# A first list of expert steps from the first nine token pairs, and the final list made between the first steps

## The diff under test

A fourth class of tiles heads the list: those that are already full after nine pairs. Two lists are made. The first comes out of the counts of nine pairs, during the token stage, and serves the first 16 steps (at least 16 tiles are full by then, whatever the routing). The final list is made between steps 0 and 3 and serves the steps from 16 on. The first steps wait for the scatters of nine pairs alone, and for the ring to be free. The sixteen blank tails are issued at steps 3 and 4 by ScalarE and at 10 and 11 by SP. All loads of `w1` are SP's. The list's products move from `row_bank[1]` and `small` to `mine_bank`.

```diff
-CUTS = (9, 17); KINDS = len(CUTS) + 1
+CUTS = (9, 17); KINDS = len(CUTS) + 2
+FULL_STEPS = 16
...
 sync:
             sp.wait_ge(a_used, take())
-            sp.wait_ge(tails_known, 1)
-            for e in (0, 1, 4, 5):
-                blank_tail(sp, e)
...
-            for b in range(3):
-                sp.wait_ge(tok_scattered[b], 16 * sum(2 * tok_shape(i)[1] for i in range(b, PAIRS, 3)))
+            for b in range(3):
+                sp.wait_ge(tok_scattered[b], 16 * sum(2 * tok_shape(i)[1] for i in range(b, CUTS[0], 3)))
             for s in range(STEPS):
-                if s % TG == 0 and s < X:
-                    sp.wait_ge(tails_blank[s // TG], 16 * TG)
-                if s in (4, 6):
-                    for e in (2 * s, 2 * s + 1):
+                if s in (10, 11):
+                    sp.wait_ge(tails_known, 1)
+                    for e in range(4 * (s - 10), 4 * (s - 10) + 4):
                         blank_tail(sp, e)
+                if s == FULL_STEPS:
+                    sp.wait_ge(steps_ready, 2)
+                    sp.wait_ge(spare_blank, 16)
...                                       # and all scatters and all tails
-                if s == 1:
-                    load_w1(sp, s, e)
                 if s >= 4:
                     sp.wait_ge(up_done, s - 3)
-                    load_w1(sp, s, e)
+                load_w1(sp, s, e)
 scalar:
             for i in range(PAIRS + 2):
                 if i == PAIRS:
                     tok_keep_turned(i - 1)
+                if i == PAIRS + 1:
+                    keep_xs(0)
...
-            for e in (2, 3, 6, 7):
-                blank_tail(act, e)
             act.wait_ge(steps_ready, 1)
-            load_w1(act, 0, expert_of(act, 0))
-            keep_xs(0)
...                                       # w1 of steps 2 and 3 likewise
             for s in range(STEPS):
                 if s + 1 < STEPS:
                     keep_h(s + 1)
                 if s + 2 < STEPS:
                     keep_xs(s + 2)
-                if s in (0, 1):
-                    for e in (10 + 4 * s, 11 + 4 * s):
+                if s in (3, 4):
+                    act.wait_ge(tails_known, 1)
+                    for e in range(4 * s - 4, 4 * s):
                         blank_tail(act, e)
 vector:
             for i in range(PAIRS + 1):
+                if i == CUTS[0] + 4:
+                    tiles_of(0)
+                if i == CUTS[0] + 7:
+                    find_steps(0)
+                if i == CUTS[0] + 10:
+                    keep_steps(0)
                 ...
             for s in range(STEPS):
                 ...                       # the step's result is kept
+                if s < 3:
+                    dve.drain()
+                    (tiles_of, find_steps, keep_steps)[s](1)
 tensor:
             for i in range(PAIRS + 2):
                 ...                       # sums, turns, gates and ranks of the pairs
+                if i == CUTS[0] + 2:
+                    count(0)
+                if i == CUTS[0] + 5:
+                    cumulate(0)
+                if i == CUTS[0] + 8:
+                    turn_steps(0)
-            rank(PAIRS - 1)               # and the counts, the sums and the turned list
...
             turn_xs(0)
             up(0)
             turn_xs(1)
+            rank(PAIRS - 1)
             for s in range(STEPS):
+                if 1 <= s <= 3:
+                    (count, cumulate, turn_steps)[s - 1](1)
                 if s + 1 < STEPS:
                     up(s + 1)
```

More of the change, by code:

```diff
@@ L151 @@
 CUTS = (9, 17)
-KINDS = len(CUTS) + 1
+KINDS = len(CUTS) + 2
 XB = KINDS * X
@@ L181, in plan_early @@
     return begins, groups, seen
+FULL_STEPS = 16
+assert 2 * sum(LASTR if v == W - 1 else P for v in tiles_until(CUTS[0])) - X * (P - 1) > (FULL_STEPS - 1) * P
 EBS, EGS, SEEN = plan_early()
@@ L356, in build @@
         step_cmp, step_lin, step_exp = (used[:, SCRATCH + k * XB:SCRATCH + (k + 1) * XB] for k in range(3))
-        assert P + 2 * XB <= 2 * P and SCRATCH + 3 * XB <= COLS
+        first_row = used[0:1, SCRATCH + 3 * XB:SCRATCH + 3 * XB + 2 * P].bitcast(I32)
+        assert P + 2 * XB <= 2 * P and SCRATCH + 3 * XB + 2 * P <= COLS
         step_row = used[0:1, 2 * P:4 * P].bitcast(I32)
@@ L374, in build @@
         counts = sb("counts", [P, XB])
+        up_to = sb("up_to", [XB, 1])
+        least = sb("least", [XB, 1])
         slot_base = sb("slot_base", [P, X])
@@ L474, in build @@
         tok_raised = sem("tok_raised")
+        counts_kept = sem("counts_kept")
         counted = sem("counted")
@@ L560, in expert_of @@
         def expert_of(eng, s):
-            return eng.value_load(step_row[0:1, P + s:P + s + 1], min_val=0, max_val=X - 1)
+            row = first_row if s < FULL_STEPS else step_row
+            return eng.value_load(row[0:1, P + s:P + s + 1], min_val=0, max_val=X - 1)
         def load_w1(eng, s, e):
@@ L661, in _, with slot_and_expert @@
                     sp.dma_start(w2_sb[:, e * FH:(e + 2) * FH, :], w2[e:e + 2].rearrange("e (k p) d -> p (e k) d", p=P)).then_inc(w2_in, 16)
-            sp.wait_ge(a_used, take())
-            sp.wait_ge(tails_known, 1)
-            for e in (0, 1, 4, 5):
-                blank_tail(sp, e)
[L669 to L674, removed]
-            for b in range(3):
-                sp.wait_ge(tok_scattered[b], 16 * sum(2 * tok_shape(i)[1] for i in range(b, PAIRS, 3)))
+            sp.wait_ge(steps_ready, 1)
+            def slot_and_expert(s):
+                row = first_row if s < FULL_STEPS else step_row
+                return sp.value_load(row[0:1, s:s + 1], min_val=0, max_val=NSLOT - P), expert_of(sp, s)
+            first_step = slot_and_expert(0)
+            for b in range(3):
+                sp.wait_ge(tok_scattered[b], 16 * sum(2 * tok_shape(i)[1] for i in range(b, CUTS[0], 3)))
+            sp.wait_ge(a_used, take())
             for s in range(STEPS):
-                if s % TG == 0 and s < X:
-                    sp.wait_ge(tails_blank[s // TG], 16 * TG)
-                if s in (4, 6):
-                    for e in (2 * s, 2 * s + 1):
+                if s in (10, 11):
+                    sp.wait_ge(tails_known, 1)
+                    for e in range(4 * (s - 10), 4 * (s - 10) + 4):
                         blank_tail(sp, e)
+                if s == FULL_STEPS:
+                    sp.wait_ge(steps_ready, 2)
+                    sp.wait_ge(spare_blank, 16)
+                    for b in range(3):
+                        sp.wait_ge(tok_scattered[b], 16 * sum(2 * tok_shape(i)[1] for i in range(b, PAIRS, 3)))
+                    for t in tails_blank:
+                        sp.wait_ge(t, 16 * TG)
                 at, e = slot_and_expert(s) if s else first_step
@@ L880, in tok_keep_turned, with keep_xs, keep_h, early_store @@
                 act.copy(tT[i % 2][:, 0:2 * n, 0:r], turn[:, :].rearrange("p (k t) -> p k t", t=P)[:, 0:2 * n, 0:r]).then_inc(tT_kept, 1)
+            def keep_xs(s):
+                act.wait_ge(xs_turned, s + 1)
+                wait(act, up_done, s - 1)
+                act.copy(xsT[s % 2], turn[:, 0:D].rearrange("p (k t) -> p k t", t=P)).then_inc(xs_kept, 1)
+            def keep_h(s):
+                if s == FULL_STEPS:
+                    act.wait_ge(steps_ready, 2)
+                e = expert_of(act, s)
+                act.wait_ge(up_done, s + 1)
+                wait(act, down_done, s - 1)
+                for c in range(FH):
+                    last = act.activation(hT[s % 2][:, c, :], row_bank[(s + 1) % 2][:, c * P:(c + 1) * P], ACT.Relu,
+                                          bias=b1_sb[:, bass.ds(e * FH + c, 1)])
+                last.then_inc(h_kept, 1)
+            def early_store(g):
+                act.wait_ge(out_ready, g + 1)
+                act.dma_start(rows_of(out, EGS[g][0], EG), e_a[g % 2]).then_inc(early_stored[g % 2], 16)
             act.wait_ge(row_kept, W)
@@ L894, in _ @@
                     tok_norm(i)
[L897 to L915, removed]
-            for e in (2, 3, 6, 7):
-                blank_tail(act, e)
             act.wait_ge(steps_ready, 1)
-            load_w1(act, 0, expert_of(act, 0))
-            keep_xs(0)
-            act.wait_ge(xs_in[1], 16)
-            load_w1(act, 2, expert_of(act, 2))
             keep_h(0)
-            load_w1(act, 3, expert_of(act, 3))
             keep_xs(1)
@@ L1111, in _ @@
             dve.memset(bin_step[:], 1.0)
+            dve.memset(up_to[:], (P - 1.0) / P - 0.498)
+            dve.memset(least[:], 1.0)
             dve.drain()
@@ L1114, in _ @@
             dve.tensor_tensor(class_m[:, XB:2 * XB - 1], class_m[:, XB:2 * XB - 1], class_t[:, 0:XB - 1], ALU.add)
+            dve.memset(up_to[0:X, :], -0.498)
+            dve.memset(least[0:X, :], 0.0)
             dve.memset(bin_step[:, 0:XB - X].rearrange("p (k e) -> p k e", e=X)[:, :, X - 1:X], 1.0 - X)
@@ L1219, in tok_choose @@
                 dve.drain()
-                if i in CUTS:
```

(75 more changed lines are left out.)

## The program it belongs to

```python
gate_logits = x @ gate_w + gate_b                       # x: 6250 x 256, normalised; 16 experts
topk_vals, topk_idx = jax.lax.top_k(gate_logits, 2)
topk_w = jax.nn.softmax(topk_vals, axis=-1)
h = jax.nn.relu(jnp.einsum('bsh,ehf->bsef', x, w1) + b1)          # 256 -> 512
expert_out = jnp.einsum('bsef,efh->bseh', h, w2) + b2             # 512 -> 256
moe = jnp.sum(topk_w[..., None] * sel, axis=2)          # sel: the two chosen experts' outputs
y = x + moe                                             # then a layer norm with gamma and beta
```

## Where the time went without the edit

| what | value |
|---|---|
| median of 3 runs | 2974.16 us (2973.25 to 2974.43) |
| the profiled execution's own time | 2970.52 us |
| its span | 2968.7 us |
| TensorE busy | 2716.3 us, 91% |
| GpSimd / VectorE / ScalarE busy | 60% / 44% / 13% |
| share of the chain that ended last | PE 89%, issue 5%, DVE 3% |
| 2470 to 2480 us: PE busy, granted clock | 3.13 of 10 us, 0.50 |
| 2500 to 2510 us: PE busy, granted clock, DMA share | 10.00 of 10 us, 1.00, 0.94 |

### Profiler output for the unedited kernel

The page is one execution under the profiler, slowest core; times in us unless marked ns, Lnnn a source line. Parts: engine busy times, 40 slices in busy tenths (PEclk is TensorE's granted clock), DMA queues, the critical chain, the costliest instruction groups (busy, mean ns, idle before and its releaser), DMA issues.

```text
span 2968.7 us, 35945 instructions
## 1 busy us (share of the span) xinstructions
PE 2716.3 (91%) x10956; PEld 1901.2 (64%) x10956; DVE 1299.2 (44%) x3104; ACT 394.2 (13%) x1028; POOL 1781.9 (60%) x1835
## 2 busy tenths in 40 slices
PE   3899787789899999899999999999999997999995
PEld 1367565556556666565655555444588886999994
DVE  6567534544455456434334433310054333435555
ACT  2510000000000000000000000000054332334442
POOL 5777777777777777777777777775023222333331
PEclk9999888899999999999999999999999997999997
DMA  9678656455655565565665554222276546878984
GB/s 289 151 274 298 215 191 200 160 181 176 207 184 195 184 204 172 192 177 185 205 188 177 160 175 147 81 86 84 91 257 175 171 150 194 253 247 275 315 285 155
DMA packets 487052, 571.85 MB, mean 193 GB/s; under 512 B 92503, under 2 KB 391133, under 8 KB 486574
## 3 DMA queue, kind: packets, MB, share of 16 engines
q1 hardware_dynamic: 233618, 367.07, 39.1%
q10 hardware_dynamic: 191148, 173.81, 18.0%
q0 software_dynamic: 62096, 28.66, 3.8%
HBM read 372.95 MB, written 200.56 MB: 193 GB/s over the span
## 4 chain that ended last, share of the span: by engine, by line
PE 89%; issue 5%; DVE 3%; DMA 1%; ACTq 1%; POOL 1%; DVEq 1%; ACT 0%; SPq 0%; POOLq 0%
PE row L1487 35%; PE row L1490 18%; PE col L1500 9%; PE col L1513 8%; PE row L1593 7%; PE col L1602 7%; PE row L1450 2%; PE eq L1584 1%; ACTq L791 1%; DMA adj<-zeros 1%; PE row L1542 1%; POOL slot_in L766 0%; DVE room L1172 0%; PE col L1443 0%; PE eq L1533 0%
## 5 line engine op out<-in xcount | busy, mean ns | idle before, releaser
L756 POOL DMA_INDIRECT adj<-tot_all,idx_all x1612 | 1544.4, 958 | 513.0 <-issue 491.0
L1487 PE MATMUL row<-room 128*128 128x512 f32 x2352 | 1053.1, 609 | 110.0 <-issue 109.4
L1487 PEld LDWEIGHTS row<-room 128*128 128x128 f32 x2352 | 459.0, 196 | 679.2 <-issue 677.4
L1490 PE MATMUL row<-room 128*128 128x256 f32 x2450 | 538.6, 380 | 4.6 <-DMA room<-adj 4.6
L1490 PEld LDWEIGHTS row<-room 128*128 128x128 f32 x2450 | 467.6, 191 | 88.6 <-issue 28.3
L1172 DVE TENSOR_TENSOR room<-row,room 128x256 f32<-128x256 f32 x49 | 20.8, 425 | 962.4 <-PE row L1490 962.4
L772 POOL DMA_INDIRECT moe_out<-room x113 | 140.6, 1244 | 299.9 <-DVE room L1366 295.8
L766 POOL DMA_INDIRECT slot_in<-room,pos_t x98 | 95.4, 974 | 323.8 <-DVE pos_t L1273 301.5
L1513 PE MATMUL col<-room 128*128 128x256 f32 x1254 | 282.2, 383 | 0.7 <-DVE room L1172 0.7
L1500 PE MATMUL col<-room 128*128 128x256 f32 x1196 | 266.8, 381 | 15.8 <-DVE room L1172 15.8
L1182 DVE TENSOR_TENSOR G<-col,G 128x512 f32<-128x512 f32 x234 | 161.6, 691 | 268.8 <-PE col L1513 135.6
(11 more groups left out here) (188 smaller groups left out, 1587.7 us busy)
## 6 DMA issues: line engine op xcount, KB each, us to landing
room<-adj SPq DMA_DIRECT2D x422, 448.0 KB
adj<-zeros ACTq DMA_DIRECT2D x45, 3136.0 KB, 13.3
room<-in_L_ffn_w SPq DMA_DIRECT2D x110, 512.0 KB, 5.2
adj<-tot_all,idx_all POOLq DMA_INDIRECT x1612
room<-adj SPq DMA_DIRECT2D x159, 128.0 KB
room<-adj SPq DMA_DIRECT2D x45, 384.0 KB
room<-slot_in SPq DMA_DIRECT2D x113, 129.0 KB, 4.1
room<-in_L_ffn_b SPq DMA_DIRECT2D x113, 128.0 KB, 4.5
```

The costliest lines, as they stand in the source:

```text
L756: pool.indirect_dma_start(adj[:, :], bass.IndirectOffsetOnAxis(ap=idx_all[:, col:col + 1], axis=0), tot_all[:, col:col + 1], None).then_in ...
L1487: last = pe.matmul(row_bank[w % 2][:, :].rearrange("p (h d) -> p h d", h=2), block_, yz(s), start=(s == 0), stop=(s == W - 1))
L1490: last = pe.matmul(row_bank[w % 2][:, D:2 * D], block_, yz(s)[:, 1, :], start=(s == 0), stop=(s == W - 1))
```

## On the chip

Change in run time: -0.42%.

The changed kernel took 2962.35 us (median of 5 runs, 2961.17 to 2965.32) where the kernel before took 2974.43 (5 runs, 2973.25 to 2979.09): a ratio of 0.9958, 95% interval 0.9948 to 0.9969, some 12 us.

What follows compares the result with a forecast made beforehand. TensorE was taken to bound the kernel on both sides of the seam. 19.6 us gained there, less 2 for lists, 6 for ScalarE's tails and 1.5 for SP's, gave 10 us gained: 2964 us, within 2956 to 2971.

Steps and rivals of the forecast that it cites:

- the seam: From the last column sum's eviction to the second step's up product: up(1) near 2474.2 in place of 2493.85, 19.6 us earlier.
- up(0) would run at the halved clock: First expert step's up product, in the seam: if still at the halved clock, it takes 3.78 us as before.
- four tails in a row on ScalarE: Steps 3 and 4: tails ahead of ScalarE's next bias and copy stall TensorE about 3 us at each, 6 us together.
- SP's eight tails at steps 10 and 11: SP's queue: the eight tails use up most of its lead in loads, costing about 1.5 us.
- the two lists' products: Small products of two lists on TensorE: about 1 us each, 2 us given back.
- The way that the forecast named to end on the other side: First 16 steps: tails and weight loads queued on SP and ScalarE stall each 1.5 us, 24 us, giving about 2979 us.
- the 9.5 us that the forecast gave back: Costs set against the seam's gain: lists' products 2 us, ScalarE's tails 6 us, SP's tails 1.5 us.
- one of its terms at nothing: The term for SP's eight blank tails at steps 10 and 11, forecast to cost about 1.5 us.

## Review

### Why the prediction was right, and where a step of it missed

The forecast was 2964 us, 10 us gained; measured were 2962.35, 12 us gained by the medians. The main cause is the one it named: the time from the last column sum's eviction to the second expert step's up product, the seam, in which TensorE mostly waited, fell from 35.87 to 15.85 us, 20.0 us, against a forecast of 19.6. Below, up(n) is the up product of step n, and a blank tail is the write of blank rows behind one expert's last row.

Why the seam was so long is shown by two runs, each with one of two waits put back. With the first loads waiting for the scatters of all pairs again, and the early list kept, the kernel took 2979.8 us (ratio 1.0020). With the final list made ahead of the steps again, and the scatter wait of nine pairs kept, it took 2977.0 (1.0010). So each alone, by the ratios, gives back 18.4 and 15.5 us of time: the two chains ran side by side, and with only one of them taken away the seam is still 33.9 or 33.6 us of its 35.9. In these traces the first rows are asked for 22.4 and 22.0 us after the last column's eviction (25.1 in the kernel before); the changed kernel asks at once, 0.2 us after it. About 1.2 us of what is left there is due to these runs' order of loads, `w1` behind the rows. Neither run is faster than the kernel before, because the costs below stay. The blank tails, the third wait taken out, were not put back by themselves; in the kernel before the first four were down 1.8 us ahead of the last scatters, so they were not the last to end.

Step by step:

- That up(0) would run at the halved clock and take 3.78 us: it took 3.75, at a granted clock of 0.50, the lower of TensorE's two levels (1.2 and 2.4 GHz). In the 10 us ahead of it TensorE was busy for 5.93 us, at a mean granted clock of 0.72. The Trainium skill, page "TensorE: Matmul & The Clock Gate", section "What's actually happening", has it that "the default state is throttled, and activity releases the throttle"; the traces agree, as the seam of the kernel before had 0.50 from 2473 to 2488, with TensorE busy for 1.99 of 15 us, and in the changed kernel from 2479 on, with TensorE busy throughout, it is 1.00.
- That four tails in a row on ScalarE would stall TensorE about 3 us at each of two steps, 6 us: the mechanism holds, the size was 2.5 us at each, 5.0 us. Only 2.98 us are idling, 2.32 and 0.66; some 2 us are products run slowly after the first stall, at a granted clock down to 0.50, and the time that they took left less to wait at the second. (With the scatters put back the two waits were 2.21 and 2.23 us, the slow product, 3.65 us, came behind the second, and up(5) to up(8) lost 6.5 us.) With ScalarE's tails issued one a step, up(5) to up(7) took 7.47 us in place of 12.48, so it is the queue and not the tails' traffic. The rows show how: ScalarE has its next bias's input by 2497, issues tails until past 2499, and starts the bias at 2499.82. The Trainium skill calls ScalarE's queue a strict FIFO, in the table at the head of the same page ("Engine queue depth"); this trace agrees.
- That SP's eight tails at steps 10 and 11 would cost about 1.5 us more: this step missed. In the changed kernel TensorE waits for no load there, as ScalarE's stalls had just given SP's loads 5 us more. With ScalarE's stalls gone the same tails cost 2.4 us at up(11), where TensorE waits for `w1`. The two costs overlap; added up they are counted twice.
- That the two lists' products would cost 2 us: 2.8. The first list's cost 1.3 us of the token stage (with the scatters put back, the first list kept and the clock at 1.00, that stage took 318.3 us against 317.0 in the kernel before), the second's 1.5 us among the steps (up(1) to up(5) took 16.53 us in place of 15.03).
- The way that the forecast named to end on the other side, tails and weight loads in queue that stall the first 16 steps by 24 us, did not come: up(1) to up(16) took 62.8 us where 15 steps of 3.73 take 56.0, so 6.8 us were lost, nearly all of it the 5.0 and 1.5 above.
- Not foreseen: 2.8 us more in the token stage of the profiled execution, beside the first list's 1.3. The windows of the kernel before there (stretch, its length, busy time and instructions of PE, PEld, DVE, ACT and POOL, TensorE's granted clock, DMA share, GB/s):

```profile
2160.00:2180.00 20.00, 19.84 (x106) 17.22 (x106) 10.53 (x56) 11.13 (x20) 3.25 (x3) 1.00 0.93 304
2180.00:2200.00 20.00, 18.28 (x100) 16.21 (x98) 10.51 (x60) 10.55 (x19) 7.58 (x8) 1.00 0.72 231
```

The same windows of the changed kernel:

```profile
2160.00:2180.00 20.00, 19.93 (x100) 17.63 (x101) 9.56 (x49) 10.39 (x19) 3.12 (x2) 0.91 0.90 284
2180.00:2200.00 20.00, 18.24 (x89) 15.62 (x88) 9.48 (x55) 11.07 (x19) 7.70 (x8) 0.91 0.75 239
```

These are no cost of the lists: TensorE's granted clock fell for a short time, behind its waits for the first pairs' chains, while the first product of a list runs only at 2269.38. The kernel before waits there as long (2.2 and 1.7 us, against 2.2 and 1.8) and kept its clock in the trace at hand. The clock fell too in the runs with the list put back and with the tails spread (0.84 and 0.91 in the lowest of these windows) and not in the one with the scatters put back. Whether it falls in other executions of the kernel before, and so whether the change has a part in it, is not shown. Nor does it explain why the medians are 12 us apart and the two profiled executions 8.5: the profiled execution of the changed kernel lies at its median (2961.99 and 2962.35), and it is that of the kernel before which lies 3.9 us below its own (2970.52 and 2974.43).

Seam, tails, lists, and 0.7 and 0.3 us of drift at the start and the end give 20.0 - 5.0 - 2.8 - 1.0 = 11.2 us; with the clock's 2.8 it is the span's 8.5, within the rounding. That the total came so near is in part luck: the seam was right, but of the 9.5 us that the forecast gave back only 7.8 came, with one of its terms at nothing, and 3.8 us came in the profiled execution that it did not have.

### What to carry to other kernels

Where a stage waits at a seam, list every chain that runs side by side ahead of it with its end time: here the list, the first blank tails and the scatters ended 21.1, 23.1 and 24.9 us after the last column's eviction, so taking out the list or the scatters alone, with the tails gone too, shortened the seam by some 2 us, and all together by 20. Work moved out of a seam goes onto some engine's queue; if that engine feeds the bound one each step (here ScalarE, 1.5 us of a 3.7 us step), issue it in portions that fit the slack of one step. Costs of two stalls on the same pipeline need not add up: here the first gave slack to the second.

### What the runs showed of the hardware

A short wait can cost more than its length, and not each time: behind the 2.32 us stall TensorE's next sixteen products took 3.48 us in place of 1.95 (granted clock 0.59 in their first half, then 0.50), while behind a stall of 2.21 us at the same step, in the run where the first loads waited for all scatters again, they took 2.02 (granted clock 1.00). Issuing one tail from ScalarE took about 0.5 us on its queue by itself, but four in a row, with a register load before each, went out one every 1.3 us (4.46 us for the four), and ScalarE's next bias, behind a register load of its own, began 5.2 us after the first (2494.61 to 2499.82).
